# Issuing the transfers of the split maxima from ScalarE's DMA queue instead of SyncE's

## What was changed

The `rows` steps leave SyncE's list and its code, and stand in ScalarE's, each right behind the `turn` step that writes `max_rows`. The wait and the transfers are the same otherwise.

```diff
 ACT_STEPS = """
     hT0 hi0.0-1 mid0.0 ...
-    turn0.0 exp0.0-3 turn1.0 heads0.0 exp1.0-2 turn2.0 attnT0 exp1.3-7 exp2.0-2 turn2.1 heads1.0 exp2.3-5
-    turn3.0 exp2.6-9 turn3.1 exp2.10-11 exp3.0-1 yT0 exp3.2 turn3.2 exp3.3 heads2.0 exp3.4-5 relu0 exp3.6 sq0 r0
-    exp3.7 turn3.3 exp3.8-11 attnT1 ...
+    turn0.0 rows0.0 exp0.0-3 turn1.0 rows1.0 heads0.0 exp1.0-2 turn2.0 rows2.0 attnT0 exp1.3-7 exp2.0-2 turn2.1 rows2.1 heads1.0 exp2.3-5
+    turn3.0 rows3.0 exp2.6-9 turn3.1 rows3.1 exp2.10-11 exp3.0-1 yT0 exp3.2 turn3.2 rows3.2 exp3.3 heads2.0 exp3.4-5 relu0 exp3.6 sq0 r0
+    exp3.7 turn3.3 rows3.3 exp3.8-11 attnT1 ...
 SP_STEPS = """
-    stack0.0-1 stack0.3-4 stack0.2 stack0.5 stack1.0-1 stack1.3-4 stack1.2 stack1.5 rows0.0 rows1.0 rows2.0-1
-    rows3.0-3 store0 store1 store2 store3"""
+    stack0.0-1 stack0.3-4 stack0.2 stack0.5 stack1.0-1 stack1.3-4 stack1.2 stack1.5 store0 store1 store2 store3"""
...
-                if step == "rows":
-                    n, heads = turns.index((t, c)), H // TURNS[t]
-                    sp.wait_ge(max_rows_ready, on_act["turn", t, c])
...
-                        sp.dma_start(to, by_part[at:at + PARTS * count]).then_inc(max_rows_in[n], 16)
...
+                if step == "rows":
+                    n, heads = turns.index((t, c)), H // TURNS[t]
+                    act.wait_ge(max_rows_ready, on_act["turn", t, c])
...
+                        act.dma_start(to, by_part[at:at + PARTS * count]).then_inc(max_rows_in[n], 16)
```

More of the change, by code:

```diff
@@ L30 @@
     hT0 hi0.0-1 mid0.0 hi0.2 mid0.1 hi0.3 hT1 mid0.2-3 hi1.0-1 mid1.0 hi1.2 v0 mid1.1 hi1.3 mid1.2 v1 mid1.3
-    turn0.0 exp0.0-3 turn1.0 heads0.0 exp1.0-2 turn2.0 attnT0 exp1.3-7 exp2.0-2 turn2.1 heads1.0 exp2.3-5
-    turn3.0 exp2.6-9 turn3.1 exp2.10-11 exp3.0-1 yT0 exp3.2 turn3.2 exp3.3 heads2.0 exp3.4-5 relu0 exp3.6 sq0 r0
-    exp3.7 turn3.3 exp3.8-11 attnT1 attnT2 exp3.12-15 heads3.0-1 yT1 yT2 attnT3 relu1 sq1 relu2 sq2 r1 yT3 r2
+    turn0.0 rows0.0 exp0.0-3 turn1.0 rows1.0 heads0.0 exp1.0-2 turn2.0 rows2.0 attnT0 exp1.3-7 exp2.0-2 turn2.1 rows2.1 heads1.0 exp2.3-5
+    turn3.0 rows3.0 exp2.6-9 turn3.1 rows3.1 exp2.10-11 exp3.0-1 yT0 exp3.2 turn3.2 rows3.2 exp3.3 heads2.0 exp3.4-5 relu0 exp3.6 sq0 r0
+    exp3.7 turn3.3 rows3.3 exp3.8-11 attnT1 attnT2 exp3.12-15 heads3.0-1 yT1 yT2 attnT3 relu1 sq1 relu2 sq2 r1 yT3 r2
     relu3 sq3 r3"""
@@ L550, in _ @@
                     act.activation(max_rows[0:rows, n, :], max_rows_ps[0:rows, :], ACT.Copy).then_inc(max_rows_ready, 1)
+                if step == "rows":
+                    n, heads = turns.index((t, c)), H // TURNS[t]
+                    act.wait_ge(max_rows_ready, on_act["turn", t, c])
+                    by_part = max_rows[0:PARTS * heads, n, :]
+                    for i in feature_tiles(t, c):
+                        first = max(c * heads, i * HPF)
+                        count = min(heads, HPF)
+                        to = stack[KROWS:MROWS, t // TPH, first % HPF:first % HPF + count, 0, i, tile(t % TPH)]
+                        at = (first - c * heads) * PARTS
+                        act.dma_start(to, by_part[at:at + PARTS * count]).then_inc(max_rows_in[n], 16)
                 if step == "exp":
```

## What the kernel has to compute

```python
q, k, v = split(layernorm(x) @ c_attn_w + c_attn_b)         # 16 heads of 16
scores = where(causal, q @ k.T / sqrt(16), lowest)          # per head, 512 x 512
attn = softmax(scores)
...                                                         # heads 0 to 2: a third of the keys weighted 1.6, renormalised
x = x + (attn @ v) @ c_proj_w + c_proj_b
z = layernorm(x);  z_prev = z shifted by one token
r = sigmoid((mu_r * z + (1 - mu_r) * z_prev) @ W_r.T)
k = (mu_k * z + (1 - mu_k) * z_prev) @ W_k.T
x = x + r * (square(relu(k)) @ W_v.T)
```

## Baseline

| quantity | value |
|---|---|
| time, median of 3 runs | 107.74 us (107.03 to 108.64) |
| span of the profiled execution, slowest core (core 2) | 112.8 us |
| spans of cores 0 to 3; granted TensorE clock | 105.7, 103.4, 112.8, 112.0 us; 0.871, 0.852, 0.748, 0.766 |
| spans of cores 4 to 7; granted TensorE clock | 103.6, 105.6, 104.2, 103.0 us; 0.885, 0.838, 0.848, 0.883 |
| PE, DVE, ACT, POOL busy (core 2) | 91.5, 57.1, 46.9, 32.1 us |
| `stack<-parts`, from issue to landing, median of 12 | 13.2 us |
| time in the chain that ended last, `stack<-parts`, `stack<-max_rows` | 11%, 6% of the span |

### Profiler output for the unedited kernel

The page is one execution under the profiler, slowest core; times in us unless marked ns, Lnnn a source line. Parts: engine busy times, 40 slices in busy tenths (PEclk is TensorE's granted clock), DMA queues, the critical chain, the costliest instruction groups (busy, mean ns, idle before and its releaser), DMA issues.

```text
span 112.8 us, 2134 instructions; the slowest of 8 cores (103.0 to 112.8 us)
## 1 busy us (share of the span) xinstructions
PE 91.5 (81%) x830; PEld 69.8 (62%) x830; DVE 57.1 (51%) x133; ACT 46.9 (42%) x98; POOL 32.1 (28%) x86
## 2 busy tenths in 40 slices
PE   4969299990019995099999999999999999699990
PEld 4958178860019552085588667776888887498850
DVE  0421693771006877035585669945805027782912
ACT  7930093660000000052087665468876651515240
POOL 6500245259000201144042734425422206201000
PEclk9999866888555555555588888888888888888888
DMA  2999206999999999200000000000000100000111
GB/s 59 166 243 315 102 0 107 109 101 111 117 115 109 102 112 122 27 0 3 7 0 2 6 3 2 1 7 0 1 0 7 46 6 0 0 0 0 46 46 46
DMA packets 5223, 6.34 MB, mean 56 GB/s; under 512 B 734, under 2 KB 4446, under 8 KB 5214
## 3 DMA queue, kind: packets, MB, share of 16 engines
q1 hardware_dynamic: 5214, 6.22, 37.3%
HBM read 2.50 MB, written 0.52 MB: 27 GB/s over the span
## 4 chain that ended last, share of the span: by engine, by line
PE 59%; DMA 25%; SPq 4%; DVE 4%; ACT 3%; issue 1%; POOL 1%
DMA stack<-parts 11%; PE pv_bank L447 11%; PE exp_bank L429 11%; PE max_bank L394 9%; DMA x_sb<-x 8%; DMA stack<-max_rows 6%; PE max_bank L399 4%; PE turn_bank L324 3%; PE max_bank L397 3%; PE front_bank L512 2%; SPq L304 2%; PE front_bank L479 2%; PE front_bank L496 2%; PE back_bank L504 2%; ACT parts L545 1%
## 5 line engine op out<-in xcount | busy, mean ns | idle before, releaser
L657 DVE TENSOR_REDUCE neg_max<-max_bank 128x1 f32<-128x384 f32 (+3 forms) x44 | 26.9, 639 | 24.7 <-PE max_bank L399 24.3
L556 ACT ACTIVATE probs<-exp_bank 128x512 f32<-128x512 f32 x40 | 22.8, 595 | 18.5 <-PE exp_bank L429 18.3
L429 PE MATMUL exp_bank<-stack 99*128 99x128 bf16 x160 | 16.8, 246 | 4.0 <-DMA stack<-max_rows 4.0
L394 PE MATMUL max_bank<-stack 96*128 96x256 bf16 (+1 forms) x48 | 18.0, 401 | 0.3
L429 PEld LDWEIGHTS exp_bank<-stack 99*128 99x128 bf16 x160 | 12.5, 111 | 8.2 <-DMA stack<-max_rows 4.3
L399 PE MATMUL max_bank<-causal_b,ident_b 128*128 128x128 bf16 x64 | 16.9, 286 | 0.0
L779 POOL TENSOR_SCALAR_AFFINE_SELECT probs<-probs 128x512 f32<-128x512 f32 x16 | 10.2, 645 | 20.6 <-ACT probs L556 20.6
L397 PE MATMUL max_bank<-stack 96*128 96x128 bf16 x32 | 8.0, 294 | 8.2 <-DMA stack<-parts 8.2
L447 PE MATMUL pv_bank<-probs,values 128*32 128x128 f32 x288 | 13.4, 321 | 0.0
L397 PEld LDWEIGHTS max_bank<-stack 96*128 96x128 bf16 x32 | 4.2, 131 | 9.0 <-DMA stack<-parts 8.7
L447 PEld LDWEIGHTS pv_bank<-probs,values 128*32 128x32 f32 x288 | 8.2, 123 | 2.4 <-issue 1.3
(11 more groups left out here) (120 smaller groups left out, 137.6 us busy)
## 6 DMA issues: line engine op xcount, KB each, us to landing
stack<-parts SPq DMA_DIRECT2D x12, 256.0 KB, 13.2
wmix_sb<-w_mix SPq DMA_DIRECT2D x1, 768.0 KB, 9.0
x_sb<-x SPq DMA_DIRECT2D x2, 256.0 KB, 5.8
wqk_sb<-w_qk SPq DMA_DIRECT2D x1, 512.0 KB, 6.5
out<-out_sb SPq DMA_DIRECT2D x4, 128.0 KB, 1.7
wproj_sb<-w_proj SPq DMA_DIRECT2D x1, 256.0 KB, 8.8
wv_sb<-w_v SPq DMA_DIRECT2D x1, 256.0 KB, 8.8
bproj_sb<-b_proj SPq DMA_DIRECT2D x1, 128.0 KB, 8.6
```

Of the source, the lines that this page charges most:

```text
L394: pe.matmul(ps[:, e * w:e * w + halves * HS].rearrange("p (f k) -> p f k", f=halves), tokens_of(0, h, KROWS, t), keys_of_halves(h, KROWS, ...
L429: mm = pe.matmul(exp_bank[n % 2][:, tile(b)], tokens_of(1, h, MROWS, kt), tokens_of(0, h, MROWS, t), start=True, stop=True)
L556: act.activation(probs[:, t % 2, c * S:(c + 1) * S], exp_bank[(EXP_BASE[t] + c) % 2][:], ACT.Exp, scale=SCALE)\
L657: dve.reduce_max(neg_max[:, t, c * m:(c + 1) * m], max_bank[n % 2][:, 0:m * w].rearrange("p (m w) -> p m w", m=m), axis=AX.X, negate=True)\
```

## Expected

The prediction took TensorE's path to set the end, without a gap after its wait for tile 0's maxima. From 107.7 us, minus 2.0 (wait), plus 0.8 (ScalarE's issues), minus 0.7 (clock) gave 105.8 us, range 103.0 to 108.4.

## Timing with the edit

New time over old: 1.0182, so slower.

The kernel became slower. With the change it takes 109.23 us (median of 4 runs, 109.05 to 110.15), beside 108.19 us before (4 runs, 107.03 to 109.7). The ratio of the times is 1.0182, 95% interval 1.0118 to 1.0246; it leaves out executions in which a part of the chip had a lower clock, and so is not the ratio of the two medians. The time lies above the forecast range of 103.0 to 108.4 us.

The account below looks back on a forecast made before the run.

Parts of the forecast that it names:

- On a queue of its own the transfer need not stand behind that set.: Tile 0's split maxima, awaited by TensorE, would land about 3 us after issue, while the second half's `stack` set still moves.
- The 2.0 us themselves: Gain from core 7's 4.94 us wait: `max2.0` moves from about 45.2 to 43.2 us, with the set landing at about 43.
- ScalarE's cost: Ten issues of 0.7 to 0.86 us become ScalarE's; some four fall between 60 and 80 us; 0.8 us added.
- The way named as the strongest to the other side: After 55 us TensorE waits for ScalarE; some 4.5 of 6.4 us show, giving 110.2 us; slower by over 2%: chance 0.11.
- The clock's 0.7 us: A wait broken by work may keep the clock, 0.50 in the wait, up on some cores; 0.7 us won in the mean.

## Looking back

### Why the prediction was wrong

The main cause of the outcome: ScalarE's time for issuing eight of the ten transfers among the exponentials makes TensorE wait, some 1.8 us in that stage, and the expected gain of 2.0 us did not come, since the first transfer landed no sooner from a queue of its own. The kernel went from 108.19 to 109.23 us, ratio 1.018 (1.012 to 1.025).

**"On a queue of its own the transfer need not stand behind that set."** This step failed. The transfer of tile 0's split maxima, issued from ScalarE, was to pass the six transfers that fill `stack` for the second half of the tokens (the set), to land 3 us after its issue instead of some 7 us, and to win 2.0 us. It took 6.8 us on core 7, and 6.4 to 8.1 us over the eight cores, beside 6.5 to 7.6 us before. The DMA records of the changed kernel, core 7, where the issue was at 39.2 us, from 39 to 44 us and from 44 to 46 us (queue: packets, MB, share of 16 engines):

```profile
q1 hardware_dynamic: 480, 0.57, 110.8%
...
q1 hardware_dynamic: 23, 0.03, 12.9%
q10 hardware_dynamic: 54, 0.01, 8.4%
```

In the first window ScalarE's queue, q10, was not served with one packet, while 480 packets of SyncE's q1 went through; its 54 came when the second half's set of `stack` transfers was nearly through. It was so on all eight cores: 470 to 650 KB of the set went between the issue and the first packet of the maxima, and at most 30 KB after it, the same with the transfer on SyncE's queue (480 to 620 KB) as on ScalarE's. Here what was issued later waited for what had been issued before, whichever of the two queues it stood on. With only this first transfer on ScalarE's queue the kernel took 107.96 us beside 107.62, ratio 1.0015 (0.9969 to 1.0061): no gain and no loss.

The Trainium skill says of this, on the page "DMA: Bandwidth & Descriptors", section "Issuing engines are not separate DMA queues", that transfers started from several engines end up on the same 16 DMA engines, and that another issuing engine saves issue time alone. The trace agrees in that the other queue brought no earlier landing: 6.4 to 8.1 us after the issue with the change, 6.5 to 7.6 us without it.

**The 2.0 us themselves** were too many. The set was put at about 43 us, by the window in which the DMA engines fell nearly quiet; it landed at 44.32 us on core 7 before the change, together with the maxima (44.13), and `max2.0`, the first maxima of tile 2, which need the set, started at 45.0, behind two chunks of `exp` matmuls. So maxima that land at once could have won 0.7 us there, the two `exp` chunks. With the transfer issued from SyncE ahead of the set's last one, the maxima landed 1.63 us ahead of the set on core 7, and the kernel took 107.37 us beside 107.64, ratio 0.9954 (0.9912 to 0.9996). With the transfer ahead of three of them it landed 2.8 us after its issue, but the set came later, and the kernel took 110.66 us beside 107.62, ratio 1.026 (1.016 to 1.036).

**ScalarE's cost** was seen, and mis-sized: 0.8 us for the issues among the exponentials, against a loss of 1.6 us from the first `exp` matmul to the last (mean 40.7 us before, without cores 2 and 3, and 42.3 after), 1.8 us where two cores spent an equal part of it at a granted clock of 0.50, and 1.8% of the time. The waits stand right behind the issues. ScalarE's timeline on core 7 after the change, around one issue, then TensorE's weight loads there:

```profile
65.40 0.25 ACT L538 ACTIVATE max_rows<-turn_bank 24x128 bf16<-24x128 bf16 x1
65.68 0.73 ACTq L550 DMA_DIRECT2D stack<-max_rows  x1
66.46 0.60 ACT L565 ACTIVATE headsT<-pv_bank 128x512 f32<-128x512 f32 x1 [0.81 <-ACT max_rows L538]
```

```profile
67.11 0.42 PEld L312 LDWEIGHTS turn_bank<-ident_f,headsT 128*128 128x128 f32 x4 [0.71 <-ACT headsT L565]
...
78.83 0.23 PEld L417 LDWEIGHTS exp_bank<-stack 99*128 99x128 bf16 x4 [0.46 <-ACT probs L556]
83.82 0.23 PEld L417 LDWEIGHTS exp_bank<-stack 99*128 99x128 bf16 x4 [0.41 <-ACT probs L556]
```

Before the change the same copy to `headsT` (62.87 us) came 0.15 us after the copy to `max_rows` (62.72); now it comes 1.06 us after it, and the transposes that need it wait 0.71 us. Each issue takes 0.73 us, and with its wait for the copy ScalarE's idle time is 0.81 us. Eight issues make some 5.8 us; a part of it is absorbed, as it seems by the two banks that the `exp` matmuls fill in turn, and the rest comes through, in pieces of 0.2 to 0.7 us. The prediction judged this by ScalarE's share of busy time over 10 us, and that says nothing of who waits at each of the seven steps. That it is ScalarE's time and not the queue is shown: with all transfers left on SyncE, and an added activation of 0.84 us on ScalarE in place of each issue, the kernel took 109.23 us beside 107.62, ratio 1.016 (1.010 to 1.023). With all but the first transfer step on ScalarE it took 110.12 us, ratio 1.026 (1.017 to 1.035). The way named as the strongest to the other side, ScalarE as what TensorE waits for, is what came about, at 1.6 to 1.8 us and not at 4.5.

**The clock's 0.7 us**, hoped for from a wait broken by work, did not come: the wait stayed. The granted clock of core 7 was 0.50 at 52 to 54 us after the change as before it; from the first `exp` matmul on, the eight cores stayed at 0.50 for 9.7 to 12.3 us, beside 9.4 to 12.9 us before (without cores 2 and 3).

### What to carry to other kernels

Moving a transfer from SyncE's queue to ScalarE's was no way past a backlog that was issued earlier; look in the DMA records for who is served between its issue and its landing, and issue it earlier, or the backlog later as far as nothing waits for that: one transfer of the set held back won some 0.5 us here, three held back cost 2.6%. Before a wait is priced, look at what the next step on that engine needs and when that lands: the smaller of the two distances is the most that can be won. An issue on a computing engine is not in its busy time; price it at each place by the step that stands right behind it and by who waits for that step.

### What the runs showed of the hardware

The queue on ScalarE was not seen interleaved with the one on SyncE while the latter had older work. On core 7 its first packet came 4.8 us after the issue (39.2 to 44.0 us), with 480 packets served on the other queue from 39 to 44 us; with next to nothing else under way the same transfer's first packet came 1.5 us after its issue (38.43 to 39.89 us, on SyncE's queue). The Trainium skill describes the engines as taking turns between the queues that have work, packet by packet ("DMA: Bandwidth & Descriptors", section "Queues, rings and completion order"); by that rule packets of the maxima would have gone between those of the set as soon as their queue had them. No such turn is seen here, on any of the eight cores, and the measurement decides. Whether the maxima's packets already stood in their queue by then, and why the order was that of arrival, these runs do not show.

The issue of a transfer took 0.73 us on ScalarE and 0.70 us on SyncE (medians of core 7), the first one 1.19 us on ScalarE and 0.86 us on SyncE.
